# Scatters that wait tile by tile, and third-phase constants loaded in the second phase

## The diff under test

The wait for weighed tiles moves into the loop over tiles. The buffers of the third phase's constants are allocated across both phases, loaded in the second phase behind the first two experts' weights, and the bias is split there by VectorE between the fourth and the fifth expert. Third-phase buffers of the same names go.

```diff
@@ phase_experts, SyncE
             for s in range(2):
                 load_expert(s, s)
+            sp.dma_start(bias[:], A["b_row"].broadcast_to([3, K.NB])).then_inc(K.s_bin, 16)
+            sp.dma_start(K.ident[:], A["ident"]).then_inc(K.s_in, 16)
+            sp.dma_start(K.lnp[:], A["l1_ln"]).then_inc(K.s_in, 16)
+            sp.dma_start(K.rev[:], A["rev"].broadcast_to([128, E8])).then_inc(K.s_in, 16)
+            sp.dma_start(K.wqkvb[:], A["wqkvb"]).then_inc(K.s_in, 16)
...
+            sp.dma_start(K.wex[:], A["wex"]).then_inc(K.s_in, 16)
+            sp.dma_start(K.eb[:], A["L1_ffn_expert_b"]).then_inc(K.s_in, 16)
@@ phase_experts, GpSimd
             def scatter(s, n, before):
-                pool.wait_ge(s_oo, n * JT)
                 if before is not None:
                     pool.wait_ge(s_sc, before)
-                pool.sem_inc(s_turn, 1)
+                    pool.sem_inc(s_turn, 1)
                 for j in range(JT):
+                    pool.wait_ge(s_oo, n * JT + (j + 1 - JT))
+                    pool.sem_inc(s_turn, 1)
                     pool.indirect_dma_start(acc_rows[:, :], ...
@@ phase_experts, VectorE: split_bias comes here, its code as before
             ch = Chain(dve, s_lst, base=ch.n + PAIR * (E8 // 2 - 2))
+            split_bias()
             for n in range(2):
                 for s in range(2):
                     expert(s, E8 // 2 - 2 + n, ch, n == 0, n == 0 and s == 0)
@@ phase_delta, SyncE
-            sp.dma_start(bias, A["b_row"].broadcast_to([3, NB])).then_inc(s_bld, 16)
-            sp.dma_start(ident[:], A["ident"]).then_inc(s_ld, 16)
-            sp.dma_start(lnp[:], A["l1_ln"]).then_inc(s_ld, 16)
...
                 load_h2(n2)
-                if n2 is not None and n2.it is None and n2.off == 0:
-                    sp.dma_start(rev[:], A["rev"].broadcast_to([128, E8])).then_inc(s_ld, 16)
-                    sp.dma_start(wqkvb[:], A["wqkvb"]).then_inc(s_ld, 16)
...
-                    sp.dma_start(wex[:], A["wex"]).then_inc(s_ld2, 16)
...
@@ phase_delta, TensorE (ScalarE and VectorE likewise wait for K.s_in)
-            pe.wait_ge(s_ld, 16 * 4)
-            pe.wait_ge(s_bias, 1)
+            pe.wait_ge(K.s_in, 16 * 8)
+            pe.wait_ge(K.s_rows, 1)
@@ phase_delta, VectorE
             def body(n2, n1, c, p, r):
-                if n1 is not None and n1.it is None and n1.off == 0:
-                    split_bias()
                 retrieve(c, 0)
```

More of the change, by code:

```diff
@@ L1018, with __init__, sb, sem @@
 ROUNDS = 13
-def phase_experts(nc, A, s_turn, z_rows, acc_rows, score_rows):
+class Constants:
+    def __init__(self, nc, ctx):
+        def sb(name, shape, dt=fp32):
+            return ctx.enter_context(nc.sbuf_tensor("c_" + name, shape, dt))
+        def sem(name):
+            return ctx.enter_context(nc.semaphore("c_" + name))
+        self.NB = 4 * C + C + E8
+        self.wqkvb = sb("wqkvb", [128, CT, 4 * C])
+        self.wout = sb("wout", [128, CT, C])
+        self.wrt = sb("wrt", [128, CT, E8])
+        self.wex = sb("wex", [128, CT, E8 * C])
+        self.eb = sb("eb", [E8, C])
+        self.ident = sb("ident", [128, 128])
+        self.lnp = sb("lnp", [128, 2, CT])
+        self.rev = sb("rev", [128, E8])
+        self.brow = sb("brow", [3, self.NB], bf16)
+        self.bpart = [sb(f"bpart{n}", [3, self.NB], bf16) for n in range(3)]
+        self.s_in, self.s_bin, self.s_rows, self.s_chain = sem("in"), sem("bias_in"), sem("bias_rows"), sem("bias_chain")
+def phase_experts(nc, A, K, s_turn, z_rows, acc_rows, score_rows):
     ctx = ExitStack()
@@ L1057, in phase_experts @@
         kept = sb("kept", [ROWT, JT])
+        bias, brest = sb("bias", [3, K.NB]), [sb(f"brest{n}", [3, K.NB]) for n in range(2)]
         lnv = sb("lnv", [128, 2, CT])
@@ L1101, in _ @@
                 load_expert(s, s)
+            sp.dma_start(bias[:], A["b_row"].broadcast_to([3, K.NB])).then_inc(K.s_bin, 16)
[3 more added lines that the diff above has]
+            sp.dma_start(K.wqkvb[:], A["wqkvb"]).then_inc(K.s_in, 16)
+            sp.dma_start(K.wout[:], A["L1_attn_w_out"].rearrange("(a p) n -> p a n", p=128)).then_inc(K.s_in, 16)
+            sp.dma_start(K.wrt[:], A["wrt"]).then_inc(K.s_in, 16)
+            sp.dma_start(K.wex[:], A["wex"]).then_inc(K.s_in, 16)
+            sp.dma_start(K.eb[:], A["L1_ffn_expert_b"]).then_inc(K.s_in, 16)
             with sp.Fori(0, E8 // 2 - 1) as it:
@@ L1431, in expert, with split_bias @@
                     make_list(s, ch, (e + 1) * (16 * JT))
+            def split_bias():
+                pre = Chain(dve, K.s_chain)
+                dve.wait_ge(K.s_bin, 16)
+                dve.wait_ge(K.s_in, 16 * 8)
+                pre.then(V.tensor_copy(K.bpart[0][:], bias[:]))
+                pre.then(V.tensor_tensor(brest[0][:], bias[:], K.bpart[0][:], ALU.subtract))
+                pre.then(V.tensor_copy(K.bpart[1][:], brest[0][:]))
+                pre.then(V.tensor_tensor(brest[1][:], brest[0][:], K.bpart[1][:], ALU.subtract))
+                pre.then(V.tensor_copy(K.bpart[2][:], brest[1][:]))
+                pre.then(V.tensor_scalar(brest[0][:], K.bpart[0][:], K.ident[0:3, 0:1], None, ALU.mult))
+                pre.then(V.scalar_tensor_tensor(brest[1][:], K.bpart[1][:], K.ident[0:3, 1:2], brest[0][:], ALU.mult, ALU.add))
+                V.scalar_tensor_tensor(K.brow[:], K.bpart[2][:], K.ident[0:3, 2:3], brest[1][:], ALU.mult, ALU.add).then_inc(K.s_rows, 1)
             PAIR = 14
@@ L1450, with phase_delta @@
 HD = HH * DH
-def phase_delta(nc, A, s_turn, acc_rows, proj_rows, o_rows, out):
+def phase_delta(nc, A, K, s_turn, acc_rows, proj_rows, o_rows, out):
     ctx = ExitStack()
@@ L1467, in pb @@
             return ctx.enter_context(nc.psum_tensor("d_" + name, shape, fp32))
-        NB = 4 * C + C + E8
         (B_QKVB, B_OUT, B_RT) = (0, 4 * C, 5 * C)
[L1471 to L1476, removed]
+        wqkvb, wout, wrt, wex, eb = K.wqkvb, K.wout, K.wrt, K.wex, K.eb
+        ident, lnp, rev, brow = K.ident, K.lnp, K.rev, K.brow
         ones3 = sb("ones3", [3, 128], bf16)
-        ident = sb("ident", [128, 128])
-        lnp = sb("lnp", [128, 2, CT])
         epsc = sb("epsc", [128, 3])
-        rev = sb("rev", [128, E8])
         h2 = [sb(f"h2{p}", [128, NT3, C]) for p in range(2)]
@@ L1500, in phase_delta @@
         xw = [sb(f"xw{n}", [128, E8, C]) for n in range(2)]
-        brest = [fold[n][0:3].rearrange("p t n -> p (t n)")[:, 0:NB] for n in range(2)]
-        bias = xw[0][0:3].rearrange("p e n -> p (e n)")[:, 0:NB]
         u = sb("u", [128, HD])
@@ L1509, in phase_delta @@
         dd = [sb(f"dd{p}", [128, NT3, C]) for p in range(2)]
-        eb = sb("eb", [E8, C])
         wt = sb("wt", [E8, NT3, 128])
@@ L1528, in phase_delta @@
         lgt = sb("lgt", [128, NT3, E8])
-        s_ld2, s_bld = sem("late_loads"), sem("bias_load")
-        s_ld, s_cst, s_bias, s_v, s_a = sem("loads"), sem("consts"), sem("bias_rows"), sem("dve_chain"), sem("act_chain")
+        s_cst, s_a = sem("consts"), sem("act_chain")
         s_h2 = [sem(f"h2_in{p}") for p in range(2)]
@@ L1654, in body @@
                 load_h2(n2)
-                if n2 is not None and n2.it is None and n2.off == 0:
-                    sp.dma_start(rev[:], A["rev"].broadcast_to([128, E8])).then_inc(s_ld, 16)
-                    sp.dma_start(wqkvb[:], A["wqkvb"]).then_inc(s_ld, 16)
-                    sp.dma_start(wout[:], A["L1_attn_w_out"].rearrange("(a p) n -> p a n", p=128)).then_inc(s_ld2, 16)
-                    sp.dma_start(wrt[:], A["wrt"]).then_inc(s_ld2, 16)
-                    sp.dma_start(wex[:], A["wex"]).then_inc(s_ld2, 16)
-                    sp.dma_start(eb[:], A["L1_ffn_expert_b"]).then_inc(s_ld2, 16)
                 store_proj(n1)
@@ L1937, in body @@
             def body(n2, n1, c, p, r):
-                if p is not None and p.it is None and p.off == 0:
-                    pe.wait_ge(s_ld2, 16 * 4)
                 reduce(p, 2)
@@ L1993, in _ @@
             act.wait_ge(s_cst, 6)
-            act.wait_ge(s_ld, 16 * 4)
+            act.wait_ge(K.s_in, 16 * 8)
             @stage
@@ L2187, in _ @@
             V = nc.vector
-            pre = Chain(dve, s_v)
             dve.wait_ge(s_cst, 6)
[L2190 to L2201, removed]
+            dve.wait_ge(K.s_in, 16 * 8)
             class Link:
@@ L2358, in build @@
         phase_tokens(nc, A, s_turn, z_rows, acc_rows, score_rows)
-        phase_experts(nc, A, s_turn, z_rows, acc_rows, score_rows)
-        phase_delta(nc, A, s_turn, acc_rows, scratch("proj_rows", (TD, B, 4 * C)), scratch("o_rows", (TD, B, C)), out)
+        with ExitStack() as ctx:
+            K = Constants(nc, ctx)
+            phase_experts(nc, A, K, s_turn, z_rows, acc_rows, score_rows)
+            phase_delta(nc, A, K, s_turn, acc_rows, scratch("proj_rows", (TD, B, 4 * C)), scratch("o_rows", (TD, B, C)), out)
 def layouts(i):
```

## What the kernel has to compute

```python
# second phase: 8 experts, each on its own top-k rows
vals, idx = jax.lax.top_k(scores.T, k)
y = _layernorm(xf[flat_idx].reshape(k, n, d), ln_gamma, ln_beta)
h = gelu(einsum('knd,nfd->knf', y, fc1s) + b1s)
o = (einsum('knf,ndf->knd', h, fc2s) + b2s) * kept_w[:, :, None]
out = xf.at[flat_idx].add(o.reshape(k * n, d))
# third phase: layer norm, projection, then a scan over the time steps
proj = normed @ w_qkvb + b_qkvb
S = S + einsum('bhi,bhj->bhij', beta_t * (v_t - S @ k_t), k_t)
o_t = S @ q_t
x + scan_out @ w_out + b_out          # then router and experts per token
```

## Where the time went without the edit

| quantity | value |
|---|---|
| time, median of 3 runs | 2445.03 us (2443.84 to 2447.84) |
| profiled execution's own time | 2447.56 us |
| its span | 2445.8 us |
| busy share PE, DVE, ACT, POOL | 82%, 69%, 45%, 38% |
| granted TensorE clock, mean | 0.904 |
| time between experts' first up-projections (TensorE, L1224) | 1040.18, 1088.10, 1136.02 us |
| last weighed tile of the last expert (DVE, L1390) | 1225.28 us, 0.48 us long |
| first statistics of the third phase (DVE, L2231) | 1252.39 us |
| first normalised tiles (ACT, L2001) | 1259.93 us, two in 1.09 us |
| first scan step (DVE, L2247) | 1310.12 us |

### Its profile

The page is one execution under the profiler, slowest core; times in us unless marked ns, Lnnn a source line. Parts: engine busy times, 40 slices in busy tenths (PEclk is TensorE's granted clock), DMA queues, the critical chain, the costliest instruction groups (busy, mean ns, idle before and its releaser), DMA issues. The chain is left out here.

```text
span 2445.8 us, 27650 instructions
## 1 busy us (share of the span) xinstructions
PE 1994.5 (82%) x8174; PEld 1365.3 (56%) x8174; DVE 1675.4 (69%) x2312; ACT 1104.9 (45%) x2168; POOL 927.2 (38%) x790
## 2 busy tenths in 40 slices
PE   6799999999951399999923449899798898988788
PEld 3466666666630366766611236666566565666566
DVE  2788888888726532210016999999999999999800
ACT  1578778787730122222112225545355453555333
POOL 0000000000000133243124787777777777777700
PEclk7899999999985599999967679999899998999889
DMA  3000000000011022232133122222122221222000
GB/s 134 13 13 25 25 13 25 12 25 12 23 27 71 11 61 65 57 99 69 13 98 87 43 48 62 76 77 77 33 59 69 76 75 43 66 50 69 20 20 10
DMA packets 103608, 119.27 MB, mean 49 GB/s; under 512 B 34903, under 2 KB 93351, under 8 KB 101210
## 3 DMA queue, kind: packets, MB, share of 16 engines
q1 hardware_dynamic: 86534, 101.93, 14.6%
q0 software_dynamic: 11520, 10.85, 2.6%
q10 hardware_dynamic: 5460, 5.41, 0.7%
HBM read 68.60 MB, written 49.52 MB: 48 GB/s over the span
## 5 line engine op out<-in xcount | busy, mean ns | idle before, releaser
L1734 POOL TENSOR_TENSOR d_mq<-d_state,d_qkvb 128x1024 f32<-128x1024 f32 x165 | 389.4, 2360 | 199.1 <-DVE d_state L2259 198.0
L1921 PE MATMUL d_py<-d_wex,d_xt 128*128 128x256 f32 x1344 | 333.2, 397 | 6.7 <-ACT d_xt L2108 6.7
L1921 PEld LDWEIGHTS d_py<-d_wex,d_xt 128*128 128x128 f32 x1344 | 255.5, 198 | 57.3 <-ACT d_xt L2108 13.4
L343 POOL COPY h<-imgs 128x148 f32 (+1 forms) x16 | 6.3, 400 | 603.9 <-DVE xh L909 585.5
L2259 DVE TENSOR_TENSOR d_state<-d_state,d_outer 128x1024 f32<-128x1024 f32 x165 | 228.1, 1382 | 5.5
L1746 POOL TENSOR_TENSOR d_fold<-d_mq 128x512 f32<-128x512 f32 x165 | 222.8, 1350 | 10.3 <-POOL d_mq L1734 7.7
L2249 DVE TENSOR_REDUCE d_pk<-d_mk 128x64 f32<-128x1088 f32 x165 | 213.6, 1295 | 14.1
L2247 DVE TENSOR_TENSOR d_mk<-d_state,d_pk 128x1024 f32<-128x1024 f32 x165 | 201.2, 1219 | 9.6 <-ACT d_qkvb L2051 4.8
L2252 DVE TENSOR_TENSOR d_outer<-d_u,d_pk 128x1024 f32<-128x1024 f32 x165 | 201.3, 1220 | 5.7
L1934 PE MATMUL d_po<-d_fold,d_ident 128*128 128x256 f32 x672 | 163.2, 399 | 45.0 <-POOL d_fold L1746 45.0
L1823 PE MATMUL d_pj<-d_wqkvb,d_nt 128*128 128x512 f32 x336 | 186.6, 682 | 0.0
(11 more groups left out here) (283 smaller groups left out, 3715.4 us busy)
## 6 DMA issues: line engine op xcount, KB each, us to landing
proj_rows<-d_pr SPq DMA_DIRECT2D x42, 512.0 KB, 2.6
d_qkvb<-proj_rows SPq DMA_DIRECT2D x56, 384.0 KB, 6.4
e_w<-in_w SPq DMA_DIRECT2D x8, 1028.0 KB
e_w<-in_w SPq DMA_DIRECT2D x8, 1024.0 KB
d_h<-acc_rows SPq DMA_DIRECT2D x42, 128.0 KB
o_rows<-d_o SPq DMA_DIRECT2D x56, 96.0 KB, 2.1
d_otm<-o_rows SPq DMA_DIRECT2D x42, 128.0 KB, 2.1
out_dram<-d_outb ACTq DMA_DIRECT2D x41, 128.0 KB
```

The source lines that it names most:

```text
L1734: V.tensor_tensor(heads(mq[t % 2][:]), heads(S[:]), along_i(D[c.par][:, t, 0:HD]), ALU.mult).then_inc(s_mq, 1)
L1921: last = V.matmul(py[:, 0:C], xt[q % 2][:, n // CT, c, :], wex[:, c, e * C:(e + 1) * C], start=False, stop=q == NQ - 1 and n == 2 * CT - 1)
```

## Timing with the edit

New time over old: 0.9934, so faster.

| | before | after |
|---|---|---|
| time, median | 2445.61 us (6 runs, 2442.71 to 2447.84) | 2429.49 us (6 runs, 2425.44 to 2432.69) |
| ratio to before | | 0.9934, 95% interval 0.9922 to 0.9947 |
| profiled execution's own time | 2447.56 us | 2429.52 us |
| its span | 2445.8 us | 2427.7 us |

The change is 16.1 us faster by the medians (interval 13 to 19 us) and 18.1 us by the two spans. Cut at five moments that both timelines have, the spans differ as follows. The last column is a second profile of the changed kernel, taken later.

A forecast was written before the change was run, and what follows sets the result against it. TensorE bounds the second phase and VectorE's scan the third; the change cuts the uncovered chain between them. Savings of 9.4 + 1.3 + 5.8 + 2.3 = 18.8 us give 2426 us, range 2421 to 2433 us.

The forecast's parts named there:

- a wait per tile lets five scatter issues go ahead of the last tile: Last expert, end of second phase: five of six scatters are issued before the last tile is ready; 9.4 us less.
- three small loads leave the place ahead of the state rows: Start of third phase: three small loads no longer stand ahead of the state loads; 1.3 us less.
- GpSimd's short operations are not held up by the bias split: Start of third phase: GpSimd's operations from power to shift ran slowly while VectorE split the bias; about 2.3 us less.
- TensorE waits for the normalised tile and not for the bias rows: Start of third phase: TensorE would wait for GpSimd's shift and one 0.6 us normalisation, not the bias rows; 5.8 us less.
- first transpose to first scan step: Third phase, last part of the chain before the scan: no saving counted in the sum, 0.
- The other side: Every expert: GpSimd's issues and VectorE's passes delay TensorE 3 us each, 24 us, time 2450 us; slower by over 0.2%: 3%.
- The fourth expert's list: Second phase: this list comes some 9 us earlier, since the expert's scatters end earlier.
- the bias split behind it: Second phase: the split, about 9.7 us, fits behind the fourth expert's list and should cost nothing.

## Review

### Why the prediction was right

The prediction said that everything between the last expert's last weighed tile and the first scan step is one chain, and that 18.8 us would go from it. The main cause of the measured outcome is this chain, and in it the scatters that are issued as their tiles become ready (9.6 us) and the bias rows that TensorE no longer waits for (5.6 us): it shrank from 84.84 to 65.52 us, 19.3 us, while the whole kernel's median fell by 16.1 us (ratio 0.9934, 0.9922 to 0.9947). Term by term:

| step of the prediction | forecast | measured in the trace |
|---|---|---|
| a wait per tile lets five scatter issues go ahead of the last tile | 9.4 us | 9.56 us (18.37 to 8.81 us from the last weighed tile to the third phase) |
| three small loads leave the place ahead of the state rows | 1.3 us | 1.18 us, and the rows land 0.35 us sooner after their issue |
| GpSimd's short operations are not held up by the bias split | 2.3 us | 2.31 us (7.42 to 5.11 us from first statistics to shift) |
| TensorE waits for the normalised tile and not for the bias rows | 5.8 us | 5.59 us (6.44 to 0.85 us) |
| first transpose to first scan step | 0 | 0.33 us |

The prediction's sum is 0.5 us short of the gap: it left out two small gains (the rows that land 0.35 us sooner and the last 0.33 us), less 0.2 us for a normalisation that needed 0.85 us and not 0.6.

The scatters. With only the wait per tile added to the old kernel, the time was 0.9959 of before (2437.27 us) and the third phase began 9.0 us after the last weighed tile, not 18.4 us. What follows the last scatter's issue, its landing included, stayed at 5.8 to 6.0 us in every profile. With only the constants and the split moved, it was 0.9959 too (2435.78 us) and the first transpose came 13.2 us after the phase's begin instead of 22.6 us. The two gaps saved, 10.2 and 9.9 us, add up to the whole within a microsecond.

The bias rows. The prediction priced TensorE's wait for the bias rows and named only the split as the work behind it. That was incomplete in its cause, not in its sum. With the constants loaded early and only the split put back behind the first statistics, the first transpose came 18.5 us after the phase's begin: 5.3 us of the delay are the split, and the remaining 4.1 us to the old 22.6 us belong to the loads. 1.2 us of those are the small loads ahead of the state rows, and 2.56 us are the split's own wait: in the kernel before, it could not begin before the projection weights had landed.

GpSimd and VectorE. Repeating the split where nothing waited for its result stretched GpSimd's chain from 3.2 to 6.1 us and moved TensorE's first transpose by 3 us; with the large constants loaded behind the state rows but no split, the chain stayed at 3.2 us. So it is the split that holds GpSimd up, and not the transfers: with the split repeated, a GpSimd operation of 0.25 us lasted 1.50 us beside VectorE's 1.49 us subtraction and ended 0.1 us after it. The Trainium skill, SBUF — State Buffer, section "Who interferes with whom", says that a VectorE instruction with two SBUF inputs contends with a GpSimd instruction that reads SBUF, and calls the port pair that the two engines share an exclusive lock. The trace agrees: VectorE's subtraction reads two SBUF tensors, started 0.08 us ahead, and kept its 1.49 us.

The other side. The prediction's strongest way to a slower kernel was this same mutual hold-up in every expert, at 3 us each. It does occur, but only GpSimd pays: its scatter issues grew from 1.590 to 1.920 us in the mean, nine of the 48 to 2.96 us or more beside VectorE's one-hot passes, while those passes kept their mean of 2.554 us and TensorE its 47.92 us between experts. The fourth expert's list, which the prediction saw some 9 us earlier, came 7.6 us earlier (1055.54 to 1047.98 us), and the bias split behind it cost nothing that shows: even with the scatters' old wait, where the split reached into the time of the fifth expert's first tile, first to last weighed tile took the same 348.02 us.

What the prediction didn't have. It held all other stretches still, and they moved by 1.2 us in sum in the traces: the experts took 1.7 us less, scan and tail 2.9 us more. This is part of why 2429.5 us came out and not 2426. In the tail, half of the 2.2 us is the place of a stretch at 1.2 GHz: 24 matmuls behind the last scan step took 7.30 us, not 6.18 us. A second profile of the changed kernel had the same tail within 0.2 us, but the kernel with the split done twice, which holds the whole change, had a tail of 134.3 us like the kernel before. So it isn't shown that the change lengthens the tail. The other 2 us between the spans' difference (18.1 us) and the medians' (16.1 us) are the profiled execution of before, which took 2447.6 us where its kernel's median is 2445.6.

Open: the 1.7 us in the experts. They are one group of 16 matmuls of the first expert, here before and after in TensorE's timeline.

```profile
880.61 5.39 PE L1239 MATMUL e_pd<-e_w,e_hid 128*110 128x256 f32 x16
```

```profile
880.65 3.71 PE L1273 MATMUL e_pd<-e_w,e_hid 128*110 128x256 f32 x16
```

The group takes 5.39 us in the kernel before, with the scatter's wait alone and with the large constants loaded late, and 3.71 us in the five profiles where all constants are loaded in the second phase. The clock granted around it was 0.66 before and 1.00 after. Why the loads, over long before, go with it was not tried. Whether the large constants had to move early at all isn't settled either. Loaded in the third phase behind the state rows they were not waited for, and the gap was 67.3 us against 65.4 us, but the times (2432.2 and 2429.8 us) are not told apart by their intervals.

### What to carry to other kernels

Where two phases meet and nothing overlaps, draw the chain and price each wait by itself: here five issues of 1.9 us, three small loads of 0.4 us, 2.3 us of held-up GpSimd operations and 5.6 us of waiting for the bias rows added up to within a microsecond of the gap's 19.3 us. Ask of a late result also when its making could begin: of the bias rows' delay only 5.3 us were the split itself, and 2.6 us were its wait for a load. Put such preparation into idle time of an engine that the earlier phase does not run at its limit, and look at who shares the engine's access to memory: a vector pass that nobody waits for can still delay the chain by holding up its neighbour. Even where the gain at one place is sure to some tenths, other stretches can move by a microsecond or two, as scan and tail did here, so read the whole time only with its interval.

### What the runs showed of the hardware that was not expected

Code placement. With the bias split in the program twice, so with eight more vector instructions ahead of the scan's loop than in the changed kernel, VectorE stood still 3.2 to 3.4 us in each of three turns of the loop (9.8 us in all), always before the same instruction, and the instruction queue had 70 packets, not 55. With the split at the same place in the third phase, but no longer in the second, there were 55 packets and no such wait. The Trainium skill, Runtime: NRT & Kernel Launch, section "Instruction fetch mechanics", says that a taken branch whose target is not in the window at hand forces a fetch of the target page. The packets and the repetition by turn of the loop fit that; no run here moved the loop without changing the work.

Clock placement. The same tail of the kernel took between 134.3 and 139.9 us over eight profiles of seven kernels, and twice nearly the same for the same kernel (136.5 and 136.7 us). What differs is which matmuls fall into the stretches at 1.2 GHz. In the longest tail, of the changed kernel with its split in the third phase, two groups of 16 matmuls took 6.54 and 6.68 us at granted clocks of 0.56 and 0.54; the same groups took 3.65 us (clock 1.00) and 5.08 us (0.72) in the changed kernel.

Scatter issue. One issue of GpSimd takes 1.58 us for 110 rows with VectorE quiet, and 2.88 us here, where it overlaps a one-hot pass of 2.55 us. Timeline after, first expert:

```profile
880.01 2.55 DVE L1406 TENSOR_TENSOR e_hotlo<-e_lo,e_lane 128x2310 bf16<-128x2310 f32 x1
...
881.14 2.88 POOL L1162 DMA_INDIRECT acc_rows<-e_oo,e_cidx  x1 [0.30 <-issue]
```
